# Score stacks filled from SBUF directly, with projections in dimension-major order

**Trace summary.** The page is one execution under the profiler, slowest core; times in us unless marked ns, Lnnn a source line. Parts: engine busy times, 40 slices in busy tenths (PEclk is TensorE's granted clock), DMA queues, the critical chain, the costliest instruction groups (busy, mean ns, idle before and its releaser), DMA issues. The chain is left out here.

```text
span 2877.8 us, 60395 instructions
## 1 busy us (share of the span) xinstructions
PE 2040.1 (71%) x15467; PEld 894.6 (31%) x15467; DVE 1778.5 (62%) x6149; ACT 1534.6 (53%) x2969; POOL 1245.7 (43%) x2130
## 2 busy tenths in 40 slices
PE   3888888888888888887788878888811114888830
PEld 1233223322222223222222222222211113777730
DVE  3788778777778787676666766766433333444433
ACT  1687777777777777665555655655511112333322
POOL 1355444444444454443333433433235553444445
PEclk9999999999999999889877988987755556999975
DMA  4344344444434443234322342343030003444433
GB/s 112 94 118 115 102 103 124 106 113 101 113 101 116 106 109 78 64 76 93 68 63 64 88 84 64 74 88 69 14 106 30 31 30 115 137 142 144 138 101 117
DMA packets 238590, 266.81 MB, mean 93 GB/s; under 512 B 22247, under 2 KB 200249, under 8 KB 238073
## 3 DMA queue, kind: packets, MB, share of 16 engines
q1 hardware_dynamic: 229144, 244.09, 33.1%
q0 software_dynamic: 9088, 18.89, 1.9%
HBM read 149.24 MB, written 115.20 MB: 92 GB/s over the span
## 5 line engine op out<-in xcount | busy, mean ns | idle before, releaser
L615 ACT ACTIVATE probs<-score_b 128x640 f32<-128x640 f32 (+4 forms) x2048 | 1114.1, 568 | 640.9 <-PE score_b L470 357.6
L742 DVE CUSTOM_DVE_ANT_0 junk<-score_a,decay 128x512 bf16<-128x512 f32 x1024 | 683.7, 686 | 230.4 <-PE score_a L447 218.1
L447 PE MATMUL score_a<-near 48*128 48x512 bf16 (+3 forms) x1552 | 567.6, 379 | 236.8 <-DVE maxima L742 156.2
L488 PE MATMUL heads_sum<-probs,values 128*9 128x256 f32 (+3 forms) x6144 | 562.9, 472 | 0.1
L447 PEld LDWEIGHTS score_a<-near 48*128 48x128 bf16 x1552 | 146.1, 95 | 793.2 <-DVE maxima L742 557.9
L742 DVE CUSTOM_DVE_ANT_0 junk<-score_a,causal 128x128 bf16<-128x128 f32 (+3 forms) x528 | 252.3, 488 | 197.2 <-PE score_a L447 173.7
L470 PE MATMUL score_b<-near 51*128 51x512 bf16 (+3 forms) x1024 | 310.6, 344 | 82.1 <-ACT probs L615 78.5
L868 POOL TENSOR_SCALAR_AFFINE_SELECT probs<-probs 128x512 f32<-128x512 f32 x256 | 163.1, 637 | 436.9 <-ACT probs L615 436.5
L861 POOL TENSOR_SCALAR_AFFINE_SELECT probs<-probs 128x512 f32<-128x512 f32 x256 | 175.7, 686 | 370.8 <-ACT probs L615 370.7
L464 PE MATMUL score_b<-near 51*128 51x128 bf16 (+3 forms) x1024 | 306.9, 309 | 2.3 <-ACT probs L615 1.4
L466 PE MATMUL score_b<-far 51*128 51x512 bf16 (+3 forms) x1024 | 295.8, 303 | 0.0
(11 more groups left out here) (201 smaller groups left out, 3241.9 us busy)
## 6 DMA issues: line engine op xcount, KB each, us to landing
near<-split_terms SPq DMA_DIRECT2D x128, 384.0 KB, 7.9
split_terms<-parts SPq DMA_DIRECT2D x96, 384.0 KB, 2.9
split_terms<-parts SPq DMA_DIRECT2D x96, 256.0 KB, 3.1
far<-split_terms SPq DMA_DIRECT2D x256, 96.0 KB, 2.4
params<-in_expert_params SPq DMA_DIRECT2D x39, 576.0 KB, 4.7
split_terms<-parts SPq DMA_DIRECT2D x96, 128.0 KB, 3.2
rows<-gathered_rows SPq DMA_DIRECT2D x39, 264.0 KB, 2.7
x_in<-in_x SPq DMA_DIRECT2D x32, 256.0 KB, 3.0
```

The costliest lines, as they stand in the source:

```text
L447: nc.tensor.matmul(ps[:, 0:keys], head_rows(par, Q_UP, h, TERM_ROWS)[:, P * qt:P * (qt + 1)], head_rows(par, K_DOWN, h, TERM_ROWS)[:, 0:ke ...
L488: last = nc.tensor.matmul(heads_sum[32 * j:32 * j + HD + 1, first:end], values[par][:, kt, HEADS_PER_GROUP * g + j, :], probs[:, slot, at: ...
L615: nc.scalar.activation(probs[:, u, 0:wide], score_b[u % 2][:, first:first + wide], ACT.Exp).then_inc(b_exped, 1)
L742: nc.vector.tensor_tensor_reduce(out=junk[:, u % 4, 0:keys], in0=ps[:, 0:keys], in1=table, scale=1.0, scalar=NEG, op0=op, op1=ALU.max, acc ...
```

**Starting point.**

| | before |
|---|---|
| time, median of 3 | 2893.49 us |
| time of the profiled execution | 2879.59 us |
| its span | 2877.8 us |
| TensorE matmul busy | 2040.1 us (71%) |
| VectorE busy | 1778.5 us (62%) |
| ScalarE busy | 1534.6 us (53%) |
| GpSimd busy | 1245.7 us (43%) |
| queue q1 (hardware, dynamic) | 229144 packets, 244.09 MB, 33.1% of 16 engines |
| 800 to 1200 us (first layer): TensorE / VectorE / ScalarE / GpSimd | 334.40 / 307.60 / 297.28 / 194.04 us, clock 0.98 |
| 1600 to 2000 us (causal): the same | 326.33 / 270.53 / 232.89 / 150.00 us, clock 0.86 |

**Reference program.**

```python
# first layer: every position sees every other, scores times a decay
qh, kh, vh = heads(q), heads(k_rec), heads(v_rec)
scores = einsum('bhqd,bhkd->bhqk', qh, kh) * scale
scores = scores * exp(-LAMBDA_DECAY * TIME_STEP * abs(idx[:, None] - idx[None, :]))
out = einsum('bhqk,bhkd->bhqd', softmax(scores), vh)
x = x + layernorm(out @ Wo)
# second layer: rotary embedding, causal mask
q = q * cos + rotate_half(q) * sin
k = k * cos + rotate_half(k) * sin
scores = where(causal, -inf, einsum('bhqd,bhkd->bhqk', q, k) * scale)
out = einsum('bhqk,bhkd->bhqd', softmax(scores), v)
h = ln(x) + out @ wo        # then the experts
```

**Modification.** The queries' and keys' weights are put in the order (odd or even head, dimension, pair) instead of (head, dimension), on the host, and so are the rotary tables. The eight pairs of one dimension then lie on eight neighbouring partitions of the projection, and one DMA from 64 partitions of `parts` to 8 partitions of a stack fills one term of one half. A stack is filled by 12 such DMAs, without the store to HBM. `far` gets a second buffer and is filled for a whole batch. Projections, splits and layer norm go to earlier steps, `residual` gets its own buffer, and the store of `y` is issued by ScalarE.

```diff
-SPLIT_AT = {DECAYED: [(1, 6), (1, 9), (2, 2), (2, 6)], CAUSAL: [(1, 12), (2, 7)]}
+SPLIT_AT = {DECAYED: [(1, 0), (1, 3), (1, 6), (1, 9)], CAUSAL: [(1, 4), (1, 8)]}
-TURN_AT = {DECAYED: (0, 15), CAUSAL: (1, 1)}
-QUERIES_AT = {DECAYED: (1, 3), CAUSAL: (1, 4)}
+TURN_AT = {DECAYED: (0, 12), CAUSAL: (0, 13)}
+QUERIES_AT = {DECAYED: (0, 14), CAUSAL: (0, 15)}
+STACK_LOADS = 2 * TERMS
+KEYS_AT = {DECAYED: (1, 1), CAUSAL: (1, 3)}
...
-        far = sb("far", [P, 2, PAIRS, SEQ], BF16)
+        far = [sb(f"far{i}", [P, 2, PAIRS, SEQ], BF16) for i in range(2)]
...
-            def store_parts(p, kind, par, i):
+            def load_stack(p, kind, par, i):
                 wait_apart(sp, sp_passed, part2_ready, tensors_before(p, kind) + i + 1)
                 k = STACKS[kind][i]
-                dst = t["scratch"][par, k].rearrange("h d n s -> (h d) n s")
-                for first, end, part in Q_RUNS if k in (Q_UP, Q_DOWN) else K_RUNS:
...
-                    sp.dma_start(dst[:, first:end, :], src).then_inc(parts_stored, 16)
-
-            def load_stack(par, k, p0, p1, signal):
-                src = t["scratch"][par, k].rearrange("(c e) d n s -> e (d n) c s", e=2)
+                loaded = near_loaded if k in (Q_UP, K_DOWN) else far_loaded
                 for odd in range(2):
-                    sp.dma_start(stacked(par, k, odd, TERM_ROWS)[:, p0:p1, :], src[odd, :, p0:p1, :])\
-                      .then_inc(signal, 16)
+                    rows = stacked(par, k, odd, TERM_ROWS)
+                    for n, part in enumerate(Q_PARTS if k in (Q_UP, Q_DOWN) else K_PARTS):
+                        sp.dma_start(rows[HD * n:HD * (n + 1), :, :], parts[HALF * odd:HALF * (odd + 1), i, part, :])\
+                          .then_inc(loaded, 16)
...
-                n = len(STACKS[kn]) if kn else 0
-                for i in range(n // 2):
-                    store_parts(p, kn, 1 - par, i)
+                if kn:
+                    wait_apart(sp, sp_passed, b_scored, 64 * b)
+                    load_stack(p, kn, 1 - par, 0)
+                    load_stack(p, kn, 1 - par, STACKS[kn].index(K_DOWN))
                 if ka:
                     load_max_rows(scored(b, 2, par, ka, kp))
-                for i in range(n // 2, n):
-                    store_parts(p, kn, 1 - par, i)
-                if ka == DECAYED:
-                    load_far(b, 3, par)
-                if kn:
-                    load_near(p, kn, 1 - par)
+                if kn == DECAYED:
+                    load_stack(p, kn, 1 - par, STACKS[kn].index(Q_DOWN))
+                    load_stack(p, kn, 1 - par, STACKS[kn].index(K_UP))
                 if ka:
                     load_max_rows(scored(b, 3, par, ka, kp))
-                if kn == DECAYED:
-                    load_far(p, 0, 1 - par)
-                if kp:
-                    wait_apart(sp, sp_passed, y_ready, q + 1)
...
+            def store_result(q, kind):
+                act.wait_ge(y_ready, q + 1)
+                dst = t["x1"][q] if kind == DECAYED else t["h"][q - decayed]
+                act.dma_start(dst.rearrange("(t p) d -> p t d", p=P), y[:, :, :]).then_inc(y_stored, 16)
```

More of the change, by code:

```diff
@@ L212, in stacked @@
             first = HALF * odd
-            return near[par][first:first + n, k, :, :] if k < 2 else far[first:first + n, k - 2, :, :]
+            return near[par][first:first + n, k, :, :] if k < 2 else far[par][first:first + n, k - 2, :, :]
         def head_rows(par, k, h, n):
@@ L221, in max_rows @@
             first = HALF * odd + MAX_ROW
-            return near[par][first:first + 3, k, :, :] if k < 2 else far[first:first + 3, k - 2, :, :]
+            return near[par][first:first + 3, k, :, :] if k < 2 else far[par][first:first + 3, k - 2, :, :]
         score_a = [pb(f"score_a{i}", [P, SEQ]) for i in range(2)]
@@ L315, in _ @@
             for odd in range(2):
-                for rows in (max_rows(0, K_DOWN, odd), max_rows(1, K_DOWN, odd), max_rows(0, K_UP, odd)):
+                for rows in (max_rows(par, k, odd) for par in range(2) for k in (K_DOWN, K_UP)):
                     sp.dma_start(rows, ones3[:, :].unsqueeze(1).to_broadcast([3, PAIRS, SEQ]))\
                       .then_inc(ones_loaded, 16)
-            wait_apart(sp, sp_passed, ones_loaded, 96)
+            wait_apart(sp, sp_passed, ones_loaded, 128)
             def load_max_rows(grp):
@@ L457, in score_minus_max @@
                     pe.wait_ge(max_rows_loaded, max_loads(b, g, kind))
-                    if kind == DECAYED:
-                        pe.wait_ge(far_loaded, 16 * FAR_LOADS * (GROUPS * b + g + 1))
+                    if kind == DECAYED and g == 0:
+                        pe.wait_ge(far_loaded, 16 * 2 * STACK_LOADS * (b + 1))
                 ps, cut = score_b[u % 2], P * (kt + 1)
@@ L539, in body @@
                               .then_inc(q_made, 1)
-                        if (g, u) == (1, 8) and kn == CAUSAL:
+                        if (g, u) == (1, 1) and kn == CAUSAL:
                             take_bank(qrot_taken, p - decayed + 1)
-                            nc.tensor.matmul(bank[:, :], wq_rot[:, :, :].rearrange("p h d -> p (h d)"), x_t[:, :],
+                            nc.tensor.matmul(bank[:, :], wq_rot[:, :, :, :].rearrange("p e d c -> p (e d c)"), x_t[:, :],
                                              start=True, stop=True).then_inc(qrot_made, 1)
-                        if (g, u) == (1, 14) and kn:
+                        if (g, u) == KEYS_AT.get(kn):
                             take_bank(k_taken, p + 1)
@@ L547, in body @@
                               .then_inc(k_made, 1)
-                        if (g, u) == (2, 2) and kn == CAUSAL:
+                        if (g, u) == (1, 5) and kn == CAUSAL:
                             take_bank(krot_taken, p - decayed + 1)
-                            nc.tensor.matmul(bank[:, :], wk_rot[:, :, :].rearrange("p h d -> p (h d)"), x_t[:, :],
+                            nc.tensor.matmul(bank[:, :], wk_rot[:, :, :, :].rearrange("p e d c -> p (e d c)"), x_t[:, :],
                                              start=True, stop=True).then_inc(krot_made, 1)
@@ L709, in body @@
                     for u in range(UNITS):
-                        if (g, u) == (1, 9) and kn == CAUSAL:
+                        if (g, u) == (1, 2) and kn == CAUSAL:
                             dve.wait_ge(qrot_made, p - decayed + 1)
@@ L713, in body @@
                               .then_inc(qrot_taken, 1)
-                        if (g, u) == (1, 15) and kn == DECAYED:
+                        if (g, u) == (1, 2) and kn == DECAYED:
                             dve.wait_ge(k_made, p + 1)
@@ L717, in body @@
                               .then_inc(scaled_ready, 1)
-                        if (g, u) == (2, 1) and kn == DECAYED:
+                        if (g, u) == (1, 3) and kn == DECAYED:
                             nc.vector.tensor_tensor(scaled[:, 3, :], bank[:, :], grow[:, :], ALU.mult)\
@@ L744, in body @@
                                 op0=op, op1=ALU.max, accum_out=maxima[:, g, qt, j % 2, j // 2:j // 2 + 1]).then_inc(a_maxed, 1)
-                        start = 2 if kn == DECAYED else 0
+                        start = 0
                         if g == 0 and start <= u < start + QT and kn:
@@ L758, in body @@
                             last.then_inc(moments_ready, 1)
-                        start = 9
+                        start = 7
                         if g == 0 and start <= u < start + QT and kn:
@@ L769, in body @@
                                 last.then_inc(xn_ready if kn == DECAYED else xr_ready, 1)
-                        if kn == CAUSAL and (g, u) in ((0, 14), (0, 15), (1, 0), (1, 1)):
-                            i = (u + 2) % UNITS
+                        if kn == CAUSAL and g == 0 and 11 <= u < 11 + QT:
+                            i = u - 11
                             if i == 0:
@@ L803, in body @@
                                   .then_inc(q_taken, 1)
-                        if (g, u) == (1, 5) and kn == DECAYED:
+                        if (g, u) == (0, 15) and kn == DECAYED:
                             nc.vector.tensor_tensor(scaled[:, 1, :], bank[:, :], shrink[:, :], ALU.mult)\
@@ L808, in body @@
                             dve.sem_inc(q_taken, 1)
-                        if (g, u) == (1, 14) and kn == CAUSAL:
+                        if (g, u) == (1, 3) and kn == CAUSAL:
                             dve.wait_ge(k_made, p + 1)
@@ L899, in body @@
                             mask(now, u // HEADS_PER_GROUP)
-                        if (g, u) == (0, 6 if kn == DECAYED else 4) and kn:
+                        if (g, u) == (0, 4) and kn:
                             c = prep_chain(p, kn)
@@ L925, in body @@
                               .then_inc(scaled_ready, 1)
-                        if (g, u) == (2, 3) and kn == CAUSAL:
+                        if (g, u) == (1, 6) and kn == CAUSAL:
```

(5 more changed lines are left out.)

62 lines of the change are left out of this document (20 added, 42 removed).

**After the run.** Slower: a run takes 18.2% more time than it did.

The changed kernel takes 3417.76 us (median of 4 runs, 3413.76 to 3425.20) against 2892.09 us of the kernel before (median of 4, one more than ahead of the change): 1.1824 times as long, 95% interval 1.1795 to 1.1853, 526 us slower. The profiled execution took 3421.26 us, with a span of 3419.5 us.

What follows compares the result with a forecast made beforehand. It took the first stage as bound by engines waiting on each other, unchanged, and the causal stage as losing 3.3 us a batch to stacks. A gain of 30 us, less 5 us for projections, gave 2,868 us, range 2,825 to 2,970.

Steps and rivals of the forecast that it cites:

- The wait of the causal stage for its stacks: Causal stage, first step of a batch: TensorE waits 3.3 us for the stacks, 53 us over 16 batches; the change removes it.
- the place where it could fail: SyncE's in-order queue at the start of group 2: 24 stack issues stand ahead of the maxima TensorE needs in group 3.
- the issue time: SyncE, start of group 2: new loads issue as fast as old ones, 0.47 us each, 11.2 us for 24.
- The forecast's own other case: SyncE's queue: at 0.74 us an issue, 24 take 17.8 us, maxima 6 and 8 us late, 3,065 us; slower overall 0.36.
- landing: Rows of maxima ahead of group 3: they land 2.4 us after issue, as the small far loads do.
- the crowded steps: Projections following one another in the one PSUM bank every second step may cost a little of the gain, 5 us.
- the expected gain: Causal stage: 3.3 us of wait removed less 1.4 us of lateness, 1.9 us a batch, 30 us in all.

**Why the prediction was wrong.**

The forecast was 2,868 us (2,825 to 2,970), somewhat faster. The time is 3417.8 us.

**The main cause.** The rows of maxima, a few small DMAs that TensorE needs at the start of a group, stand on SyncE's in-order queue behind 24 stack loads. TensorE waits 8.1 us a batch for them in the first layer and 9.5 us in the causal stage. With nothing altered but the order of the issues, so that the maxima stand between the stacks, the changed kernel took 3061.7 us: 356 us of the 526 are the order. With the old steps of the projections besides it took 1.0313 of the time before, and with half of the causal queries' loads moved behind the maxima 1.0056. So, taken in this sequence, 15.3 of the 18.2% are the order, 2.4 the steps, and 0.6 are left, with the direct copies all in place. And 24 such copies put into the kernel before, ahead of the same maxima, made it 1.1528 times as long by themselves.

**What was right.** The wait of the causal stage for its stacks, 3.3 us a batch, was there to be gained, and the change removed it. Loading the queries' stack ahead of the keys' store in the kernel before, and nothing else, brings 0.9886 of its time. The forecast also named the place where it could fail, the queue ahead of the maxima.

**The step that failed first: the issue time.** The forecast took 0.47 us a load from the old stack loads, so that 24 would take 11.2 us, just in time in the first layer and 1.4 us late in the causal stage. They take 16.2 to 17.1 us, 0.67 to 0.71 each, and that has nothing to do with their bytes: with a sixteenth of them they took 16.7 us. The old loads went from memory to 48 partitions in one call, and the price of another form was carried over unmeasured. The forecast's own other case, at 0.74 us an issue, said 6 and 8 us of lateness a batch, close to the 8.1 and 9.5 measured, but it was given as a tail and not as the likely case. Even its 3,065 us were 353 short, for it counted the lateness alone.

**The second: landing.** The forecast let the maxima land 2.4 us behind their issue. In the causal stage TensorE went on some 3.7 us behind it in one batch and 7.3 us or more in the next, because the maxima share the DMA engines with 64 KB loads that keep half of these busy (0.47 to 0.51). With loads of a sixteenth of the bytes it was 1.2 us in every causal batch, the waits fell to 5.7 us a batch in both stages, and the time was 128 us lower.

**The third: the crowded steps.** Projections close together in one PSUM bank were put at 5 us in all. In the kernel before, with the new steps and its own order of loads, they cost 5.5 us in every batch of the first layer (73.3 against 67.8) and 1.6 in the causal stage, and the whole kernel took 3000.5 us, ratio 1.0333. This was a size, and wrong by more than ten times. TensorE's stop at the shared bank is 1.6 us a batch of it; its clock was lower there too, 0.91 against 0.96, and the two were not separated. With the steps put back behind the mended order, the first layer fell from 74.0 to 68.9 us a batch.

**What the forecast did not have: the clock.** The waits alone, less the 3.3 us gained, are 16 x (8.1 + 9.5 - 3.3) = 229 us of the 526. In the causal stretch the granted clock of the changed kernel is 0.72 on the mean, against 0.84; right behind a wait read there it stands at 0.50, the lower of its two levels (1.2 GHz), and a scoring matmul of 512 columns takes 0.60 us in place of 0.38. TensorE was busy for 205.7 us more with the same matmuls. How much of the 526 us that makes was not separated, and it is not the wait's doing alone: with the maxima issued by ScalarE the causal wait was 0.6 us in 600, but the clock 0.62, and the batch gained only 1.4 us.

**What the direct path is worth.** With the order mended, the old steps and half of the causal queries' loads behind the maxima, the direct loads come to 1.0056 of the kernel before: no gain. The keys' twelve loads then make TensorE wait 37.2 us in 9 causal batches, 4.1 each, where it waited 3.3 for the old loads. The trip through memory is gone, but twelve issues have taken its place, and the expected gain was not reached in any order that was run.

**What to carry to other kernels.**

Ask of every bulk transfer which small, urgent DMA will stand behind it on the same queue, and price the number of issues before the bytes: 24 issues were 16 to 17 us whether each carried 64 KB or 4 KB. A duration may be carried to a new DMA only if its form is the same; else measure one of the new form. And moving work earlier to relieve one wait can open another: with the keys' split two steps earlier 0.9886 of the time before became 1.0061, and ScalarE waited 1.6 us a batch for GpSimd's sum.

**What the runs showed of the hardware that was not expected.**

- An issue on SyncE took 0.43 us for a constant on 128 partitions; 0.60 to 0.67 us for copies of 64 KB between 64 partitions and 8 or 64, from SBUF or from memory; 0.81 us from 8 partitions to 8; and 0.70 to 0.73 us for 6 KB to 3 partitions. A copy from 64 partitions to 8 took 0.61 us with 64 KB and with 4 KB. Bytes and memory do not explain the differences, and it stays open what does.
- Copies in SBUF from 64 partitions to 8 kept under half of the DMA engines busy (0.46 at 79 GB/s), those from 128 to 16 kept 0.90 busy (134 GB/s). Copies from 64 to 64 stayed under a half too (0.41 at 94 GB/s).
- 6 KB issued by SyncE behind 24 loads of 64 KB landed 3.7 us after its issue in one causal batch and 7.3 us or more in the next; behind 24 loads of 4 KB it was 1.2 us each time.
- The same small loads issued by ScalarE landed in time among the same bulk loads, 1.6 us of wait in place of 57.3, but cost ScalarE 88.8 us in 600.
